# End of the first narrow attention joined to the ternary feed forward, and a new step order in the second narrow attention

**Trace summary.** One profiled execution on the slowest core, in us unless ns is written; L12 is line 12 of the kernel. 1 busy time (PEld: TensorE's weight loads), 2 busy tenths in 40 slices (PEclk: granted clock), 3 DMA queues, 4 the chain that ended last, 5 costly groups with the idle time before them and its releaser, 6 DMA issues.

```text
span 3627.7 us, 60094 instructions
## 1 busy us (share of the span) xinstructions
PE 3315.8 (91%) x22422; PEld 2702.7 (75%) x22422; DVE 2381.0 (66%) x4723; ACT 1597.5 (44%) x3449; POOL 1305.6 (36%) x1206
## 2 busy tenths in 40 slices
PE   7999999978999689997999879998789999999987
PEld 6899899956877456656999734444578999999975
DVE  6677777873323478866444546776667777777786
ACT  5666666521111255552222223334245565565551
POOL 1013334422243478742222235555422222222342
PEclk9999999989999899998999979999999999999999
DMA  3236676224645210001111054543000000000001
GB/s 131 81 125 225 221 233 195 71 89 161 255 167 192 70 28 23 16 5 59 36 36 50 1 142 108 133 117 85 21 13 19 18 19 7 18 13 18 19 1 50
DMA packets 153783, 296.89 MB, mean 82 GB/s; under 512 B 18041, under 2 KB 71417, under 8 KB 148761
## 3 DMA queue, kind: packets, MB, share of 16 engines
q1 hardware_dynamic: 147256, 272.60, 23.7%
q0 software_dynamic: 6240, 20.45, 1.6%
HBM read 390.12 MB, written 95.68 MB: 134 GB/s over the span
## 4 chain that ended last, share of the span: by engine, by line
PE 36%; DVE 8%; issue 3%; ACT 2%; POOL 1%; DMA 1%; SPq 0%; POOLq 0%; DVEq 0%; ACTq 0%
PE banks L107 33%; PE banks L218 4%; DVE nrec L2791 1%; DVE nmx L101 1%; ACT P L81 1%; DVE st L274 1%; DMA nqT<-nmT 0%; DVE X L90 0%; DVE X L98 0%; POOL kst L90 0%; DVE P L94 0%; DVE PL L90 0%; DVE xn L95 0%; DVE K L90 0%; SPq L104 0%
## 5 line engine op out<-in xcount | busy, mean ns | idle before, releaser
L90 DVE TENSOR_TENSOR X<-X,banks 128x512 f32<-128x512 f32 x352 | 239.1, 680 | 142.8 <-PE banks L107 142.4
L101 DVE TENSOR_REDUCE nmx<-banks 128x4 f32<-128x1024 f32 (+2 forms) x256 | 238.8, 954 | 120.8 <-PE banks L107 120.8
L81 ACT ACTIVATE nPT<-banks 128x1024 f32<-128x1024 f32 x192 | 196.3, 1023 | 235.4 <-PE banks L107 235.2
L90 POOL TENSOR_TENSOR slo<-sraw,shi 128x512 fp32r<-128x512 f32 x96 | 125.3, 1306 | 377.5 <-ACT shi L84 371.6
L107 PE MATMUL banks<-XH,tT 128*128 128x256 f32 x1024 | 247.8, 286 | 8.8 <-DVE XL L90 5.9
L107 PE MATMUL banks<-XL,tT 128*128 128x256 f32 x1024 | 246.4, 284 | 0.0
L107 PE MATMUL banks<-woh,OH 128*128 128x512 f32 x512 | 215.6, 421 | 10.7 <-DVE X L90 8.7
L90 POOL TENSOR_TENSOR kst<-kst,mhalf 128x4 f32<-128x4 f32 x64 | 64.7, 1011 | 428.6 <-DVE kst L95 428.6
L107 PE MATMUL banks<-WU,exh 128*128 (+1 forms) x624 | 206.6, 403 | 13.0 <-DMA WU<-expert_parts 11.0
L81 ACT ACTIVATE P<-banks,nb,qst 128x256 f32<-128x256 f32 x256 | 141.3, 562 | 159.2 <-DVE nb L90 159.1
L107 PEld LDWEIGHTS banks<-XH,tT 128*128 128x128 f32 x1024 | 198.3, 194 | 11.7 <-DVE XL L90 7.7
(11 more groups left out here) (459 smaller groups left out, 10798.7 us busy)
## 6 DMA issues: line engine op xcount, KB each, us to landing
WU<-expert_parts SPq DMA_DIRECT2D x39, 4096.0 KB
WD<-expert_parts SPq DMA_DIRECT2D x39, 2048.0 KB
sraw<-in_moe_w SPq DMA_DIRECT2D x96, 256.0 KB, 3.2
expert_parts<-shi SPq DMA_DIRECT2D x96, 256.0 KB
expert_parts<-slo SPq DMA_DIRECT2D x96, 256.0 KB
head_stacks<-nTK SPq DMA_DIRECT2D x48, 256.0 KB
head_stacks<-nTQ SPq DMA_DIRECT2D x48, 256.0 KB, 3.0
nkT<-head_stacks SPq DMA_DIRECT2D x64, 192.0 KB, 4.4
```

Of the source, the lines that this page charges most:

```text
L81: return self.e.activation(out, in_, func, **kw)
L90: return self.e.tensor_tensor(out, a, b, op)
L101: return self.e.tensor_reduce(out, a, AX.X, op, **kw)
```

**Starting point.**

| | us |
|---|---|
| median of 3 runs | 3626.41 (3621.02 to 3630.95) |
| the profiled execution: own time, span | 3629.45, 3627.7 |
| busy PE, PEld (share of the span) | 3315.8 (91%), 2702.7 (75%) |
| busy DVE, ACT, POOL | 2381.0 (66%), 1597.5 (44%), 1305.6 (36%) |
| chain that ended last: PE, DVE, issue | 36%, 8%, 3% |
| mean granted TensorE clock | 0.966 of full speed |
| the 40 us ahead of the first barrier, the ternary stage, the second narrow attention | 1630 to 1670, 1670 to 2080, 2080 to 2560 (read from the trace, rough) |

**Computes.**

```python
x = x + L0_xattn(ln(x), ctx);  x = x + L0_ffn(ln(x))         # 8 experts, top 2
# layer 1: 16 heads of 32, 240 keys and 16 more with a softmax of their own, both results added, then Wo and bo
q = ln32((x @ Wq + bq)); k = ln32(y_main @ Wk + bk); k_dca = ln32(kv_dca[:, :, 0])
ctx = softmax(q k^T / sqrt(32)) v + softmax(q k_dca^T / sqrt(32)) v_dca
x = x + ctx @ Wo + bo
# layer 1: ternary feed forward, 512 -> 2048 -> 512
quant = lambda w: clip(round(w / mean|w|), -1, 1) * mean|w|
x = x + (silu(ln(x) @ quant(W_up)^T) * (ln(x) @ quant(W_gate)^T)) @ quant(W_down)^T
# layer 2: 32 heads of 16, rotary positions on q and k, softmax(q k^T / 4) v, then Wout and bout
x = x + L2_xattn(ln(x), ctx, pos, pos);  x = x + sum_r ln(x) @ F_r / sqrt(8) + bias
x = x + L3_xattn(ln(x), ctx);  x = x + L3_ffn(ln(x))         # 16 experts
```

**Change tried.** In the first narrow attention the last steps no longer stand where `PLACES` puts them but in a list written by hand, `ENDING`. The four chunks of weight 0 and two of weight 1 are made in it, at six places; the load of both raw weights is issued 50 units earlier (place 220 in place of 270), for which the V tiles are split and q and k stacks share a buffer, so that the room is free. The norms of tiles 0 and 1 (`tn`), their turns (`tt`) and their low parts (`tl`) run in it too. The last `pv` writes to banks 2 and 3, the projections of tiles 13 and 15 to bank 7, and VectorE adds bo to the last tile. The ternary stage then begins with the two chunks of weight 1 that are left. In the second narrow attention the table has new places: `s` and `st` both at even units, so that they stand in pairs, `ps` between them, projections, turns and V earlier, `out` and `add` later.

```diff
@@ -1718,17 +1718,22 @@
...
-            "out": (48.5, 51.5), "add": 54, "make": 30, "stat": 95.5, "gl": -116.5, "ga": -94, "gn": -82.5, "gt": -74,
+            "out": (48.5, 51.5), "add": 54, "stat": 64, "gl": -116.5, "ga": -94, "gn": -82.5, "gt": -74,
...
-        2: {"ps": (2, 3, 5, 8.5, 10, 11, 12.5, 14), "st": (0, 2, 5, 6.5, 8.5, 10.5, 12.5, 14),
-            "s": (-10, -9, -7.5, -5, -3, -0.5, 2, 3.5), "pv": (6, 9.5, 13, 16), "div": (11.5, 16.5), "mt": (-3.5, 5),
-            "kp": -66, "krd": -65.5, "krp": -63, "qp": (-57, -55), "qrd": -54.5, "qrp": -52,
-            "kt": -50.5, "kl": -49.5, "kw": -45, "qt": -47, "ql": -46, "qw": -41.5, "rk": (-18, -15), "rq": (-17.5, -14.5),
-            "vp": -20, "vb": -19, "out": (34.5, 37), "add": 35.5, "stat": 45.5,
-            "kt1": (-11.5, -24.5), "qt1": (-13.5, -26.5)}}
+        2: {"ps": (1, 3, 5, 7, 9, 11, 13, 15), "st": (0, 2, 4, 6, 8, 10, 12, 14),
+            "s": (-12, -10, -8, -6, -4, -2, 0, 2), "pv": (5, 9, 13, 17), "div": (11, 18.5), "mt": (-5, 3),
+            "kp": -69, "krd": -68.5, "krp": -66, "qp": (-65, -65), "qrd": -64.5, "qrp": -62,
+            "kt": -57, "kl": -56, "kw": -51.5, "qt": -49, "ql": -48, "qw": -43.5, "rk": (-18, -15), "rq": (-17.5, -14.5),
+            "vp": -29, "vb": -28, "out": (39, 39), "add": 40, "stat": 49,
+            "kt1": (-5, -18), "qt1": (-11.5, -24.5)}}
 
     EARLY = ("kp", "krd", "krp", "qp", "qrd", "qrp")
+
+    ENDING = """s60 st58 pv28 make(0,0) add11 s61 k3(15,1) mt(15,0) s62 st59 div28 make(0,1) st60 s63 st61 stat10 pv29 mt(15,1)
+                make(0,2) out(12,0) out(12,1) stat11 div29 add12 out(13,0) out(13,1) st62 add13 make(0,3) pv30 tn0 tn1 st63
+                make(1,0) div30 pv31 stat12 tt0 tt1 div31 out(14,0) out(14,1) out(15,0) out(15,1) tl0 tl1 stat13 make(1,1)
+                add14 add15 stat14 stat15"""
...
@@ -1767,16 +1772,25 @@
...
-            put(16 * 15 + at["make"], "make", 0)
+            put(16 * 15 - 20, "load", 0)
...
+        if L == 2:
+            return steps
+        named = {f"{kind}{a}".replace(" ", ""): (kind, a) for kind, a in steps}
+        for r, c in ((0, 0), (0, 1), (0, 2), (0, 3), (1, 0), (1, 1)):
+            named[f"make({r},{c})"] = "make", (r, c)
+        for t in range(2):
+            for kind in ("tn", "tt", "tl"):
+                named[f"{kind}{t}"] = kind, t
+        ending = [named[x] for x in self.ENDING.split()]
+        return [x for x in steps if x not in ending] + ending
...
@@ -1832,11 +1846,12 @@
             for i, (n, shape) in enumerate((("XF", [128, 4, 1024]), ("gt", [128, 2, 2, 512]), ("xn", [128, 2, 512]), ("r12", [128, 512]))):
                 w[n] = self.at("n" + n, shape, F32, self.xh_at + (0, 16384, 24576, 28672)[i])
             side("OT", [128, 2, 4, 256], F32)
-            side("V", [128, 2, 3, 512], F32)
+            side("V0", [128, 3, 512], F32)
             side("cb2", [128, 2, 512], F32)
+            side("V1", [128, 3, 512], F32)
             over = self.top
-            sb("qT", [128, 2, 8, 256], F32R)
-            sb("kT", [128, 2, 8, 256], F32R)
+            sb("qk", [128, 2, 2, 8, 256], F32R)
+            w["qT"], w["kT"] = w["qk"][:, :, 0, :, :], w["qk"][:, :, 1, :, :]
...
@@ -2299,8 +2314,8 @@
...
-            if step == "make":
+                sp.dma(w[f"V{b % 2}"][112:128, 2, :], self.DC[16 * b:16 * b + 16, 512:1024]).then_inc(S[f"vd{b % 2}"], 16)
+            if step == "load":
                 self.sp_make_early(sp)
...
@@ -2422,11 +2437,21 @@
                 pool.wait_ge(S["n_o"], t + 1)
                 pool.wait_ge(S["n_y"], 2 * (b - 1))
                 pool.tt(w["OT"][:, b % 2, ch, :], x[:, 0:256], x[:, 256:512], ALU.add).then_inc(S["n_oa"], 1)
-            if step == "add":
+            if step == "tn":
+                self.pool_ln(pool, 3, t)
+            if step == "add" and not (l1 and t == NT - 1):
                 x = self.X[:, t, :]
                 pool.wait_ge(S["n_bo"], k)
                 pool.wait_ge(S["n_xa"], t + 1)
                 pool.tt(x, x, w["bo"][:], ALU.add).then_inc(S["n_xb"], 1)
+
+    def sum_banks(self, t):
+
+        return self.banks[2:4] if t == 31 else self.banks[4:6]
+
+    def out_bank(self, L, t):
+
+        return self.banks[7 if L == 1 and t in (13, 15) else 6]
...
         S, w, l1, banks = self.S, self.W[L], L == 1, self.banks
@@ -2440,6 +2465,9 @@
             if step == "ln":
                 self.pe_ln(pe, 4, t)
                 self.wait_xt(pe, 4, t)
+            if step == "tt":
+                pe.wait_ge(S["n_e"], 64)
+                self.pe_ln(pe, 3, t)
...
@@ -2521,19 +2549,23 @@
                 pe.wait_ge(S["n_e"], 2 * t + 2)
                 pe.wait_ge(S["n_vv"], 2 * b + 2 if l1 else 4 * b + 4)
                 pe.wait_ge(S["pool_one"], ONE["ready1" if l1 else "ready2"])
+                zo, zs = self.sum_banks(t)
                 if l1:
-                    pe.wait_ge(S["n_o"], t)
+                    if t < 31:
+                        pe.wait_ge(S["n_o"], t)
+                    else:
+                        pe.wait_ge(S["n_mx"], 2 * 64)
...
-                            pe.mm(banks[4][32 * i:32 * i + 32, 0:256], w["V"][:, j, kt, h], P(i, kt), kt == 0, kt == 1, True)
+                            pe.mm(zo[32 * i:32 * i + 32, 0:256], w[f"V{j}"][:, kt, h], P(i, kt), kt == 0, kt == 1, True)
...
                     for kt in range(2):
                         for i in range(4):
-                            m = pe.mm(banks[5][32 * i:32 * i + 32, 0:256], w["os" if kt else "o1"][:], P(i, kt), kt == 0, kt == 1, True)
+                            m = pe.mm(zs[32 * i:32 * i + 32, 0:256], w["os" if kt else "o1"][:], P(i, kt), kt == 0, kt == 1, True)
...
@@ -2551,10 +2583,14 @@
                 if i == 0:
                     pe.wait_ge(S["n_oa" if l1 else "n_o"], 4 * b + 4)
                     pe.wait_ge(S["n_wo"], k)
-                    self.wait_projected(pe, L, w["before6"][step, t])
+                    if l1 and t in (13, 15):
+                        pe.wait_ge(S["n_mT"], 32)
+                        pe.wait_ge(S["n_xa"], 14 if t == 15 else 0)
+                    else:
+                        self.wait_projected(pe, L, w["before6"][step, t])
                 for c in (2 * i, 2 * i + 1):
                     left = w["OT"][:, b % 2, c, 128 * (t % 2):128 * (t % 2) + 128]
-                    m = pe.mm(banks[6][:], left, w["wo"][:, c, :], c == 0, c == 3)
+                    m = pe.mm(self.out_bank(L, t)[:], left, w["wo"][:, c, :], c == 0, c == 3)
                 if i == 1:
                     m.then_inc(S["n_y"], 1)
...
@@ -2576,6 +2612,10 @@
                     act.wait_ge(S["n_loq"], max(w["stack"]["q", (t - 8, hh)] for hh in range(2)) + 1)
                 act.wait_ge(S["ln_turned"], ln_at(2, t))
                 act.acopy(self.queries(L, t), z7).then_inc(S["xh"], 1)
+            if step == "tt":
+                act.wait_ge(S["n_y"], 14)
+                act.wait_ge(S["gsum"], 3 * NT)
+                self.act_ln(act, 3, t)
...
@@ -2700,7 +2740,9 @@
             keys = w["bkv"][:].rearrange("p (h e d) -> p h e d", e=2, d=32)
         for step, t in w["steps"]:
             if step == "make":
-                self.dve_make(dve, 0)
+                if t[0] == 1:
+                    dve.wait_ge(S["n_st"], 60)
+                self.dve_make(dve, *t)
...
-                    dve.e.reciprocal(w["rec"][:], banks[5][:, 0:256]).then_inc(S["n_r"], 1)
+                    dve.e.reciprocal(w["rec"][:], self.sum_banks(t)[1][:, 0:256]).then_inc(S["n_r"], 1)
...
-                    dve.tt(w["r12"][:], banks[4][:], w["r12"][:], ALU.mult).then_inc(S["n_o"], 1)
+                    dve.tt(w["r12"][:], self.sum_banks(t)[0][:], w["r12"][:], ALU.mult).then_inc(S["n_o"], 1)
...
@@ -2795,21 +2837,31 @@
             if step == "add":
                 x = self.X[:, t, :]
                 dve.wait_ge(S["n_y"], t + 1)
-                dve.tt(x, x, banks[6][:], ALU.add).then_inc(S["n_xa"], 1)
+                dve.tt(x, x, self.out_bank(L, t)[:], ALU.add).then_inc(S["n_xa"], 1)
             if step == "stat":
+                if l1 and t == NT - 1:
+                    dve.wait_ge(S["n_bo"], 16)
+                    dve.wait_ge(S["n_xa"], NT)
+                    dve.wait_ge(S["n_xb"], NT - 1)
+                    dve.tt(self.X[:, t, :], self.X[:, t, :], w["bo"][:], ALU.add).then_inc(S["n_xb"], 1)
                 dve.wait_ge(S["n_xb"], t + 1)
                 self.dve_stat(dve, 3 if l1 else 5, t)
+            if step == "tn":
+                dve.wait_ge(S["n_lok"], w["stack"]["k", (13, 1)] + 1)
+                for k in (0, 1) if t == 0 else (2,):
+                    self.dve_ln_var(dve, 3, k)
+                self.dve_ln_norm(dve, 3, t)
+            if step == "tl":
+                dve.wait_ge(S["n_y"], 14)
+                dve.wait_ge(S["n_lok"], w["stack"]["k", (15, 1)] + 1)
+                self.dve_ln_low(dve, 3, t)
 
 
 
     def ternary_steps(self):
-        yield "norm", 0
```

(34 more changed lines are left out.)

**Estimate beforehand.** TensorE was taken to bound the kernel in both places, though idle around the first barrier. About 11 us there (4, 2.9, 2.7, 1.5 and 2 saved, 2 handed back) plus 8 in the second attention made 19: 3607 us, range 3590 to 3624.

**Outcome.** The kernel now needs 0.5% less time.

The changed kernel takes 3607.47 us (median of 5 runs, 3603.77 to 3613.09) against 3626.41 us (3621.02 to 3630.95), a ratio of 0.995 with a 95% interval of 0.9937 to 0.9962. The profiled execution has a span of 3606.4 us at a mean granted clock of 0.969 (before 3627.7 and 0.966); busy PE went from 3315.8 to 3299.9 us.

The account below looks back on a forecast made before the run.

Parts of the forecast that it names:

- the first part: Around the first barrier, end of first attention into feed forward: gap, stalls and slow clock shrink, about 11 us saved.
- The gap behind the last projection: Around the first barrier: 8.3 us to the first matmul shrink to some 4; the 2.9 us second-weight stall goes.
- Ahead of the barrier: End of first attention: last projection in its own bank saves 2.7 us; moved VectorE work hands perhaps 2 back.
- The term for the VectorE work: Ahead of the last division: two chunks of the second weight and two norms hand perhaps 2 us back.
- the term for the wait: Ahead of the barrier: the last projection, in its own bank, no longer waits for the previous tile's addition, 2.7 us.
- The slow stretch: Around the first barrier, 1668 to 1680 us: a shorter gap should spare about 1.5 us of slow clock.
- Inside the feed forward: Behind the barrier: VectorE about 5 us lighter, third weight and next norms earlier, 2 us saved.
- The second attention: Second narrow attention: later projections and earlier turned maxima give waits slack; a fifth of 41 us, 8, is saved.
- the three waits: TensorE idle in the second attention: 14.0 us for divided output, 15.9 for row of maxima and exponentials, 11.3 for reductions.
- more slack for single waits: Second attention: later projections and maxima turned 1.5 to 2 units earlier give each wait more slack; 8 us.
- The strongest way to the other side: VectorE sets the end ahead of the barrier, new second-attention waits open: time ends near 3638; chance of slower 0.07.

**Why the prediction was right, and which of its steps were not.**

**The time.** Forecast 3607 us, measured 3607.47, a ratio of 0.995 (0.9937 to 0.9962). That the two are half a microsecond apart is luck: the first part gained less than its term (6 to 9 us for 11), the second more (10 for 8), and the traces hold 2.8 us that the change did not make. The main cause of the gain is in two parts that act on their own: around the first barrier the gap ahead of the feed forward fell from 8.3 to 3.2 us and a 2.9 us wait behind it went, and in the second attention the new step order made TensorE's busy time 11.6 us shorter (439.3 to 427.7) at the same idle time. Put in alone, the join of the first attention with the feed forward took 0.9978 of the time before (0.9963 to 0.9993, some 8 us), and the new places of the second attention alone 0.9961 (0.9942 to 0.998, some 14 us).

**The gap behind the last projection.** Forecast: 8.3 us shrink to about 4, and the 2.9 us stall for the second weight goes. Measured: 3.2 us are left, and no wait for that weight. Right.

**Ahead of the barrier.** Forecast: 2.7 us less, as the last projection has a bank of its own and no longer waits, and 2 us more for the VectorE work put ahead of the last division, 0.7 gained in all. This step failed. The wait between the last two projections went, but they now start behind a wait of 6.17 us for the last divided output and run at a granted clock of 0.59 over the 6 us window in which they start, where it was 1.00 before: 9.55 us for both, against 3.67 and 3.70. Counted from the 61st of the 64 exponentials of this attention, the last projection ends after 36.6 us in place of 32.6, 4.0 us lost. The term for the VectorE work was too small, 4.6 us in place of 2, and the term for the wait too large: of its 2.7 us the slow clock left 0.6. The slow stretch was counted only behind the barrier, as 1.5 us to be spared; it partly moved ahead of it. With the norms of the first two tiles put back behind the barrier the last projection ended 2.9 us earlier, only 1.1 us later than before the change, and the kernel took 0.994 of the time before (0.9923 to 0.9956): this piece of the join is a trade and gives little. The Trainium skill, in TensorE: Matmul & The Clock Gate, Part 1: The HAM clock gate, says that the throttled clock is the default state and that activity releases it. By that rule work moved onto another engine's path can slow TensorE as well as stop it; the trace agrees, with 0.59 in the window that holds the end of the 6.17 idle us and the first projection matmuls.

**Inside the feed forward.** Forecast: 2 us, as VectorE is lighter at its start. From the first to the last `thf`, the products of the feed forward, 375.2 us became 373.4 in the changed kernel and 370.6 with the join alone, the same code in both. The size was near, but the two differ by more than the term, and no run shows that the lighter VectorE is the cause. The join as a whole was forecast at 11 us; from the 61st exponential to the last `thf` it gave 6.1 in the changed kernel and 9.2 alone, and some 8 by the measured times.

**The second attention.** Forecast: a fifth of 41 us of waits, 8 us. The stage went from 511.9 to 501.5 us, 10.4; over five kernels the old order took 511.9 and 517.6 us and the new one 501.5, 505.1 and 506.5. The size was near, the mechanism was not: TensorE's idle time in the stage did not fall by 8 us, it was 72.6 and then 73.8. The reading of the three waits was right for two. That for the divided output fell from 14.0 to 3.1 us, that for the row of maxima and the exponentials from 15.9 to 9.5. That for the reductions was forecast to shrink and rose from 11.3 to 25.3, with the turn of the maxima from 1.8 to 8.5. The table of places could have told: the two turns moved 1.5 and 2 units earlier, the last scores that each waits for only 1 and 1.5, so that one unit in place of one and a half lies between them. What the sum left out is the busy time: in the middle of the stage the output projections took 29.6 us in place of 36.3, of which some 4.6 us are put down to the slow clock behind their waits and 2.1 to running in blocks of eight matmuls, and the query-major scores, now always right behind the key-major ones, 27.6 in place of 30.8 (the key-major ones 32.2 in place of 31.2).

**What makes the gain there.** The prediction read it as more slack for single waits. The runs show that it is the order as a whole. The new places of the scores and what follows them, put in alone, made the kernel 87 us slower (1.024), the later output projection alone 76 us (1.0209), the new places of all projections and turns alone 70 us (1.0193); only together are they faster. With the V projection moved by two units in the changed kernel, away from between a pair of scores and the turn of their maxima, the kernel took 0.9981, and the stage 514.2 us: the turn's wait for the reductions rose from 0.3 to 10.6 us in the middle of the stage, and the whole gain of the new order was gone. Each pair of scores has one larger step behind it, and the reduction hides there. That this covers all of the difference between old and new order is argued from these four kernels, not shown step by step: no run puts only the blocks of eight matmuls, or only the pairs, into an order that is otherwise whole.

**The strongest way to the other side** was named as VectorE setting the end ahead of the barrier, together with new waits in the second attention. Both came about (4.0 us lost ahead of the barrier, some 21 us more of waiting for reductions) and were outweighed.

**What to carry to other kernels.**

In a loop of many small steps of several engines, a step's place is worth what it covers: ask of each large matmul which reduction or exponential runs behind it before moving it, and change a table of places as a whole, since half of a good one was worse here than the old one by 70 to 87 us. Work moved ahead of a barrier is free only off the chain that ends there; here some six microseconds of VectorE work in front of the last division (four ternary chunks of 1.24 us and two norms) and the slow clock behind it cost 4 us of the 10 that were saved behind the barrier. Price a wait of TensorE with the slow matmuls that follow it.

**What was not expected of the hardware.**

- The granted clock raised the price of waiting by six tenths. In the middle of the second attention, the same 1572 matmul rows were busy 206.5 us before and 227.7 with only the scores and what follows them moved, the mean granted clock 0.97 and 0.88; 34.5 of the 55.7 us lost there were idle time, the rest is slower work.
- The two levels can be read from starts: the feed forward's 256-column matmuls start 213 ns apart right behind the barrier (1672.35, 1672.56, 1672.77), at the lower level, 1.2 GHz, and 118 and 113 ns apart some microseconds later (means of 1677.75 to 1681.87 and of 1687.97 to 1692.73), at 2.4 GHz. The Trainium skill, in TensorE: Matmul & The Clock Gate, Part 1 (Wait — 56ns, not 53.3ns?), gives columns / 1.2 GHz for the throttled clock and columns / 2.4 GHz + 2.5 ns for the full one, an estimate of 213 and 109 ns here; the first agrees, the second is 4 to 9 ns below the trace.
- The same steps can differ between kernels by the clock alone. The second attention's middle, with the same steps and 13.6 to 13.7 us of idle time ahead of the query-major scores, took 212.5, 214.3 and 217.7 us in three kernels, at a mean clock of 0.98, 0.97 and 0.95; TensorE idled 13.9 to 14.0 us in each.
- From the first to the 61st exponential of the first attention the traces show two lengths, 349.3 to 349.5 us and 346.8 to 347.0, in kernels with the old and with the new first attention alike. It is the clock again, and 2.5 of the 2.6 us are there by the 17th: up to it the kernel before took 95.5 us at a mean granted clock of 0.95 and the changed one 93.0 at 0.98, with 9.0 us of idle time in both. Why the clock fell in one and not in the other is open; no part of the change explains it, as the kernel with only the new second attention took 93.0 us too.
